# One-hot rows for the sums of two graph-attention streams, made by VectorE instead of ScalarE

## What was changed

ScalarE made each half with ten operations abs(dloc - iota), one a tile, and one pass relu(1 - that) over the half. Now VectorE makes each half with one comparison iota == dloc over 128 x 1280 elements, both operands broadcast. On VectorE's queue the first stands behind the scans and ahead of add 1, and the second behind the expansion of the next chunk's one-hot matrix (`st`) and ahead of adds 3 and 4. VectorE, in place of ScalarE, also waits before the first slot for the stores of the skip rows, which lie in the same memory as `lent`.

```diff
@@ ScalarE
-                        def onehots(c, k, half):
-
-                            for s in range(half * CP, (half + 1) * CP):
-                                ins = act_e.activation(lent4[:, k, s, :], iota_row[:, :], ACT.Abs, scale=-1.0,
-                                                       bias=dloc_e[:, bass.ds(c * CB + s, 1)])
-                            ins.then_inc(hot_chain.sem, 1)
-                            act_e.wait_ge(hot_chain.sem, hot_chain.at(c * 2 + half + 1))
-                            whole = lent4[:, k, half * CP:(half + 1) * CP, :].rearrange("p s n -> p (s n)")
-                            act_e.activation(whole, whole, ACT.Relu, scale=-1.0, bias=ones[:, 0:1]).then_inc(hot.sem, 1)
-
                         def slot(c, k, j):
-                            onehots(c, k, 0)
                             act_e.wait_ge(jumped.sem, jumped.at(c + 1))
                             act_e.activation(jump[:, :], jump[:, :], ACT.Exp, scale=-1.0).then_inc(shrunk.sem, 1)
                             act_e.wait_ge(maxed.sem, maxed.at(c + 1))
                             act_e.activation(top[:, :], less[:, :], ACT.Exp).then_inc(weighed.sem, 1)
-                            onehots(c, k, 1)
                             if later(c, 1):
                                 take(c + 1, 1 - k)
                         needed = own_register(act_e, "needed")
                         take(0, 0)
-                        act_e.wait_ge(sq_split.sem, sq_split.at(NG))
-                        for sig in skip_stored:
-                            act_e.wait_ge(sig.sem, sig.at(16 * NG))
                         slots(act_e, slot)
@@ VectorE
+                        def onehots(c, k, half):
+
+                            cells = slice(half * CP, (half + 1) * CP)
+                            of = dloc_e[:, bass.ds(c * CB + half * CP, CP)].unsqueeze(2).to_broadcast([P, CP, P])
+                            dve.tensor_tensor(lent4[:, k, cells, :], iota_row[:, :].unsqueeze(1).to_broadcast([P, CP, P]), of,
+                                              ALU.is_equal).then_inc(hot.sem, 1)
+
...
                             dve.tensor_tensor_scan(top[:, ::-1], close[:, ::-1], less[:, ::-1], -BIG, ALU.add, ALU.max)\
                                .then_inc(scanned.sem, 1)
+                            onehots(c, k, 0)
                             if behind:
                                 add(c - 1, ws, 1)
                             dve.wait_ge(ended.sem, ended.at(c + 1))
...
                                 expand(c + 1, 1 - k)
+                            onehots(c, k, 1)
                             if behind:
                                 add(c - 1, ws, 3)
                                 add(c - 1, ws, 4)
...
+                        for sig in skip_stored:
+                            dve.wait_ge(sig.sem, sig.at(16 * NG))
                         slots(dve, slot)
```

More of the change, by code:

```diff
@@ L783, in conv_stream @@
                 (idx_in, idx_ready, pairs_in, taken, dl_in, fl_in, ew_in, st_made, q_made, q_used, summed, turned, scanned, ended, crossed, jumped, shrunk,
-                 carried, maxed, weighed, back, scaled, marked, pv_made, hot_chain, hot, stepped, added, rescaled, chained,
+                 carried, maxed, weighed, back, scaled, marked, pv_made, hot, stepped, added, rescaled, chained,
                  cleared, changed) = (
@@ L788, in conv_stream @@
                         "crossed", "jumped", "shrunk", "carried", "maxed", "weighed", "back", "scaled", "marked", "pv_made",
-                        "hot_chain", "hot", "stepped", "added", "rescaled", "chained", "cleared", "changed"))
+                        "hot", "stepped", "added", "rescaled", "chained", "cleared", "changed"))
                 issuing = signal("issuing")
@@ L1214, in conv_stream @@
                           cs_jumped=NCH, cs_shrunk=NCH, cs_carried=NCH, cs_maxed=NCH, cs_weighed=NCH, cs_back=NCH,
-                          cs_scaled=NCH - 1, cs_changed=NCH - 1, cs_marked=NCH, cs_pv_made=PV_OPS * NCH, cs_hot_chain=2 * NCH, cs_hot=2 * NCH,
+                          cs_scaled=NCH - 1, cs_changed=NCH - 1, cs_marked=NCH, cs_pv_made=PV_OPS * NCH, cs_hot=2 * NCH,
                           cs_stepped=CP * NCH, cs_added=CP * NCH, cs_rescaled=2 * (NCH - 1), cs_chained=LINKS * NCH,
```

## What the kernel has to compute

```python
def _transformer_conv(x, src, dst, ea, Wq, bq, Wk, bk, Wv, bv, We, Ws, bs, H, C):
    n = x.shape[0]
    q = (x @ Wq + bq).reshape(n, H, C)
    k = (x @ Wk + bk).reshape(n, H, C)
    v = (x @ Wv + bv).reshape(n, H, C)
    e = (ea @ We).reshape(-1, H, C)
    kj = k[src] + e
    vj = v[src] + e
    alpha = jnp.einsum('ehc,ehc->eh', q[dst], kj) / jnp.sqrt(jnp.asarray(C, x.dtype))
    amax = jax.ops.segment_max(alpha, dst, num_segments=n)
    p = jnp.exp(alpha - amax[dst])
    denom = jax.ops.segment_sum(p, dst, num_segments=n)
    w = p / denom[dst]
    msg = (vj * w[..., None]).reshape(-1, H * C)
    out = jax.ops.segment_sum(msg, dst, num_segments=n)
    return out + x @ Ws + bs
...
h = _transformer_conv(x, src, dst, ea, Wq1, ..., bs1, HEADS, OUT_DIM)
out = _transformer_conv(h, src, dst, ea, Wq2, ..., bs2, HEADS, OUT_DIM)
```

## Baseline

| | before |
|---|---|
| time, median of 3 runs | 6697.54 us (6686.8 to 6699.82) |
| time of the profiled execution | 6695.11 us |
| its span | 6693.0 us |
| TensorE matmul busy | 3383.7 us (51%) |
| VectorE busy | 3638.0 us (54%) |
| ScalarE busy | 2144.5 us (32%) |
| GpSimd busy | 3585.2 us (54%) |

### Profiler output for the unedited kernel

The page is one execution under the profiler, slowest core; times in us unless marked ns, Lnnn a source line. Parts: engine busy times, 40 slices in busy tenths (PEclk is TensorE's granted clock), DMA queues, the critical chain, the costliest instruction groups (busy, mean ns, idle before and its releaser), DMA issues. The chain is left out here.

```text
span 6693.0 us, 98746 instructions
## 1 busy us (share of the span) xinstructions
PE 3383.7 (51%) x20584; PEld 2711.2 (41%) x20585; DVE 3638.0 (54%) x8692; ACT 2144.5 (32%) x5703; POOL 3585.2 (54%) x3896
## 2 busy tenths in 40 slices
PE   5676666666656555536777603533333353333332
PEld 3566566554555444524334303322223232223222
DVE  5666666665656655556888789522322222223233
ACT  2455545542555555534555509200000020000001
POOL 2555555532555555512666405366666636666664
PEclk8777878876666666657999955755666575565656
DMA  5454544543333333311221100211111131111111
GB/s 188 131 155 142 154 150 148 154 147 115 110 110 111 110 105 109 110 63 55 66 63 62 49 1 0 104 43 45 45 45 45 45 105 45 44 45 45 45 45 53
DMA packets 370081, 570.72 MB, mean 85 GB/s; under 512 B 86197, under 2 KB 246610, under 8 KB 369362
## 3 DMA queue, kind: packets, MB, share of 16 engines
q0 software_dynamic: 139248, 311.93, 16.3%
q1 hardware_dynamic: 230626, 256.84, 11.6%
HBM read 509.61 MB, written 58.86 MB: 85 GB/s over the span
## 5 line engine op out<-in xcount | busy, mean ns | idle before, releaser
L884 POOL DMA_INDIRECT ring<-kv_table,idx x1568 | 1508.2, 962 | 1108.7 <-DMA ring<-kv_table,idx 653.4
L2383 POOL DMA_INDIRECT rows_in<-rel_table,idx x1568 | 1492.0, 952 | 785.9 <-DMA rows_in<-rel_table,idx 392.7
L1452 PE MATMUL ps_s<-rows_in,onehot 128*128 x3520 | 725.5, 390 | 1564.5 <-SPq L2401 1329.3
L1452 PEld LDWEIGHTS ps_s<-rows_in,onehot 128*128 128x128 f32 x3520 | 676.4, 295 | 1613.6 <-issue 1611.6
L1491 DVE TENSOR_TENSOR acc<-acc,ps_s 128x128 f32 x880 | 250.8, 285 | 1387.1 <-PE ps_s L1452 1369.8
L1029 PE MATMUL ps_s<-pv,lent 128*128 128x136 f32 x3520 | 820.0, 386 | 107.9 <-DVE acc L1094 107.7
L1029 PEld LDWEIGHTS ps_s<-pv,lent 128*128 128x128 f32 x3520 | 706.1, 280 | 145.9 <-DVE acc L1094 134.4
L1461 DVE TENSOR_SCALAR onehot<-iota_row,dloc_e,ewn_e 128x128 f32<-128x128 f32 x1772 | 550.0, 359 | 288.8 <-issue 163.5
L1111 DVE TENSOR_TENSOR key<-ps_q,key 128x528 f32<-128x528 f32 x440 | 306.7, 707 | 562.1 <-ACT pv L982 287.5
L981 ACT COPY key<-ring 128x256 f32 x880 | 352.8, 401 | 698.8 <-PE ps_s L1029 383.5
L987 ACT ACTIVATE lent<-iota_row,dloc_e 128x128 f32<-128x128 f32 x1760 | 531.6, 387 | 54.0 <-DVEq L1204 54.0
(11 more groups left out here) (368 smaller groups left out, 4902.6 us busy)
## 6 DMA issues: line engine op xcount, KB each, us to landing
dl_row<-dloc_slots SPq DMA_DIRECT2D x132, 640.0 KB, 4.1
eb<-in_edge_attr SPq DMA_DIRECT2D x440, 128.0 KB
ring<-kv_table,idx POOLq DMA_INDIRECT x1568
rows_in<-rel_table,idx POOLq DMA_INDIRECT x1568
rel_table<-y_out SPq DMA_DIRECT2D x24, 1024.0 KB, 4.2
flags<-flag_rows SPq DMA_DIRECT2D x88, 168.0 KB
lo_row<-lo_rows SPq DMA_DIRECT2D x32, 288.0 KB, 4.2
from_src<-score_table,idx POOLq DMA_INDIRECT x400, 2.4
```

The source lines that it names most:

```text
L884: pool.indirect_dma_start(ring3[:, s % (2 * RING), :], None, kv_table, bass.IndirectOffsetOnAxis(ap=idx[:, s:s + 1], axis=0))\
L1452: last_mm = pe.matmul(to, one(n, j), ring_rows(places[m], j), start=(j == 0), stop=(j == 1))
L2383: pool.indirect_dma_start(rows3[:, t, :], None, table, bass.IndirectOffsetOnAxis(ap=idx[:, t:t + 1], axis=0))\
```

## Expected

Each chunk was taken as one long VectorE and TensorE chain, lengthened 1.6 us, 70 us a layer; gather waits leave 35 us in layer 1, 5 us in layer 2. 6698 + 40 = 6738 us, 8 in 10 between 6702 and 6785.

## On the chip

Slower: a run takes 1.0% more time than it did.

| | before | after |
|---|---|---|
| time, median of 10 runs each | 6696.57 us (6674.02 to 6731.05) | 6765.95 us (6747.19 to 6776.46) |
| ratio | | 1.0103, 95% interval 1.0085 to 1.0121 |
| span of the profiled execution | 6693.0 us | 6758.3 us |
| layer 1, first gather to last add | 113.50 to 1484.65: 1371.2 us | 114.24 to 1532.68: 1418.4 us |
| layer 2, first gather to last add | 1574.23 to 2902.91: 1328.7 us | 1621.63 to 2961.07: 1339.4 us |

The kernel became slower by 69 us, 1.0%. By the start times of the gathers and adds in the timeline, layer 1 took 47 us more and layer 2 11 us more, in one profiled execution each; the span grew by 65 us, so some 7 us lie outside the two streams.

A forecast was written before the change was run, and what follows sets the result against it.

The forecast's parts named there:

- ScalarE's one-hots: Both attention streams: removing some 10.5 us per chunk from ScalarE gains nothing, as it returns as idle time.
- A comparison: VectorE, two per chunk over 128x1280: about 1.4 us each, from a product over 128x2560 taking 2.81 us.
- The first comparison: Ahead of VectorE's wait for the transposed ends, 1.2 us per chunk: it costs about 0.2 us.
- the second comparison: Ahead of adds 3 and 4 and the scaling of the values, without a gap: it costs all its 1.4 us.
- The wait for gathers: Per chunk 1.7 us in layer 1, hiding half (35 us stay); 4.8 us in layer 2, hiding all but 5 us.
- the gathers keep their pace: GpSimd's gathers filling the ring, both layers: the forecast reckoned with no slowing of them and gave no size.
- The rival outcome: Gathers' pace sets both layers and their waits swallow the 1.6 us: about 6698 us, within 0.2%; chance of same 0.22.

## Looking back

### Why the prediction was right in direction and within its range, and what it missed

The forecast was 6738 us, slower by 40 us; the measured time is 6766 us, slower by 69 us, inside the range of 6702 to 6785 us.

The main cause of the loss is the longer chain of layer 1: VectorE got two comparisons of 1.47 us per chunk in a queue that sets the pace there, and 47 of the loss of some 69 us lie in that layer, by first gather to last add (1418.4 us in place of 1371.2). The longer chain alone does nearly as much: with one input of the comparisons read from PSUM, GpSimd's gathers took 962 ns, and layer 1 took 45.5 us more with the comparisons in the chain than with the same comparisons in VectorE's waits, on the same chip (1430.1 and 1384.6 us). Needless VectorE sums of the same duration and one SBUF input, in the places of the comparisons, left the gathers at 958 ns and cost 0.54% of the whole. The second cause is that the comparisons, with both inputs in SBUF, held up GpSimd's gathers (962 to 1023 ns each in layer 1, 956 to 1014 ns in layer 2). The 11 us of layer 2 are put down to this, by elimination: the longer chain without held-up gathers cost nothing there (1321.8 us in the chain and 1325.8 in VectorE's waits, both with one input in PSUM). The comparisons moved into VectorE's waits held up the gathers all the same (1025 ns) and cost 0.90%; moved and with one input read from PSUM they cost 0.15%.

- ScalarE's one-hots were forecast to be worth nothing, since ScalarE waits anyway. That held: its busy time fell by 761.5 us (2144.5 to 1383.0), and its wait for TensorE's sums grew from 101.3 to 224.8 us in 600 us of layer 1.
- A comparison was forecast at 1.4 us from a product of twice the size; it took 1.47 us.
- The first comparison was to cost 0.2 us, as it stood in a wait of 1.2 us for TensorE's transposes of the tiles' ends. This step failed. VectorE's add 1 (the sums of pair 1) stands behind it, TensorE's step 3 (the matmuls of pair 3) waits for add 1, and TensorE's next transposes, which carry the maxima from tile to tile, stand behind step 3. From the second scan to these transposes a chunk of layer 1 took 4.26 us, 3.62 before, so about 0.6 us (layer 2: 3.55 and 2.61). With VectorE making only the second half, the loss was 0.49% in place of 1.03%, so the second comparison doesn't carry most of it.
- The second was to cost its whole 1.4 us. That held: from `st` to the scaling of the values a chunk took 3.20 us, 1.86 before, so 1.34 us.
- Between the two, a cost came that the forecast didn't have: from the carry transposes to `st` a chunk of layer 1 took 3.01 us, 2.45 before. VectorE waits there for a small product of TensorE's, 18.3 us over 20 chunks in place of 7.9, and this product stands behind step 4. In one chunk's timeline step 4 ran at a granted clock of 0.50, the 1.2 GHz level, after the change (834.80:836.90 us), and at 0.89 before it, so mostly at 2.4 GHz (810.60:811.80 us). In layer 2 this stretch stayed at 2.49 us.
- The wait for gathers was to hide half of the cost in layer 1, leaving 35 us, and all but 5 us in layer 2. Measured are 47 and 11 us. Both sides of this sum were too small. The three stretches together grew by 2.5 us a chunk in layer 1 and 2.3 us in layer 2, where the forecast had 1.6. And VectorE's waits ahead of its products, for TensorE's queries and for the gathered rows that ScalarE copies, gave more: from 118.6 to 85.4 us in 600 us of layer 1 (1.7 us a chunk, where 0.8 was forecast) and from 149.7 to 104.5 us in layer 2 (2.3 us a chunk, where 1.5 was forecast). That the total fell into the range is in part luck, as the two errors go against each other.
- That the gathers keep their pace was taken for granted, and this step failed too. A chunk's longer chain can hide in a wait for gathers only to the end of that wait, and the comparisons themselves made the gathers slower. The rival outcome, that the gathers' pace would swallow the whole cost, fell in layer 1, where GpSimd came to wait for ring room (35.4 us, 7.6 before); in layer 2, where 2.3 us a chunk came down to 11 us in all, it nearly held.

That VectorE can hold up a gather was in the trace of before: beside the bf16 expansion `st`, one gather took 1.35 us where its neighbours took 0.95. It was not asked whether the new operation would do so too. The Trainium skill, SBUF — State Buffer, section "Who interferes with whom", says that a VectorE instruction with two SBUF inputs contends with a GpSimd instruction that reads SBUF, as its second input comes through the shared read interface. The runs agree: with both inputs in SBUF gathers of 1.80 and 1.90 us stand beside a comparison, and with one input in PSUM the mean gather of layer 1 is 961 ns.

What stays open: the gathers held up cost 11 us at most in layer 2 of the change, yet with the comparisons moved that layer took 1370.8 us, and 1325.8 us with the PSUM input added (on another chip). GpSimd's waits for earlier gathers to land took up part of the lengthening with the change and none with the comparisons moved: in 600 us of layer 2 they were 147.0 us in 88 waits before, 133.5 in 87 with the change and 136.1 in 79 with the comparisons moved, so 1.67, 1.53 and 1.72 us each. Why, no run tells.

### What to carry to other kernels

Moving work from an engine that waits to one whose queue is the chain is paid as far as the waits in that queue don't take it up, even where one engine's single operation does what the other took eleven for: in layer 1 the three stretches grew by 2.5 us a chunk, and about 1.1 us of it (47 us over 44 chunks) stayed. A wait ahead of an instruction hides work only if nothing else that others need stands behind that work in the same queue. When GpSimd issues gathers at a pace near that of the chain, ask of every new VectorE operation where its inputs lie: here one input from PSUM in place of SBUF was worth 0.75% with the comparisons in VectorE's waits. When two paths are of nearly equal length, test faults singly and together: undoing one here brought back no more than a third (1.0090 and 1.0073 of before, in place of 1.0103), undoing both nearly all (1.0015).

### What the runs showed of the hardware that had not been expected

The hold-up is one-sided. In VectorE's waits a comparison with two SBUF inputs took 1486 ns and one with an input in PSUM 1481 ns, in the chain 1471 and 1469 ns, so VectorE lost nothing, while the mean gather went from about 961 to 1025 ns. By the timeline of the change, 60 of the 348 gathers of 400:1000 us ran beside a comparison, for 1.39 us each in the mean and 2.55 us at most, and the 288 others took 0.95 us; with the comparisons moved and one input in PSUM, the 52 beside one took 0.95 us. A sum of the same duration with one SBUF input (1467 ns) left the gathers at 958 ns.

TensorE's granted clock followed the place of the comparisons. The windows view, 400:1000 us (busy time and count of each engine, then the clock, the DMA share and GB/s), of the kernel before, after, and with the comparisons moved and one input in PSUM:

```profile
400.00:1000.00 600.00, 411.98 (x2983) 367.79 (x2984) 376.95 (x788) 313.74 (x907) 345.25 (x369) 0.80 0.50 151
```

```profile
400.00:1000.00 600.00, 426.92 (x2883) 370.83 (x2883) 419.57 (x811) 131.74 (x441) 359.71 (x361) 0.74 0.49 146
```

```profile
400.00:1000.00 600.00, 395.80 (x2943) 352.19 (x2944) 425.15 (x810) 139.46 (x459) 341.23 (x365) 0.80 0.51 148
```

The mean grant, over stretches at 1.2 and at 2.4 GHz (0.50 and 1.00), is 0.80 before and 0.80 with the comparisons in VectorE's waits and one input in PSUM (0.78 with both in SBUF), and 0.74 with the change, where TensorE's weighted sums wait longer for the adds ahead of them (57.4 us against 44.2). It is 0.74 as well with the needless sums and with one input in PSUM in the chain. TensorE did fewer matmuls in more busy time (2883 in 426.92 us against 2983 in 411.98). So part of the chain's price in layer 1 goes with a lower clock. The stretch from the carry transposes to `st`, which got no comparison, grew by 0.56 us a chunk, some 25 us over 44 chunks: that is an estimate of what it costs before waits elsewhere take up a share. Why the grant fell was not taken apart.
